# A two-layer decoder on one core: self-attention score groups started earlier, their row-maximum subtraction put on GpSimd, and three smaller moves

## What was changed

Four things change, all at the places shown below.

- Scan: for channel groups 1 to 3, delta times u is formed by GpSimd (`step_inputs`), ahead of its product of unit 14, instead of by DVE at the group's start.
- Expert network: the load of the second half's sorted rows is issued after two stored results, not three.
- Self-attention: PE's queue starts the scores of group 0 after two projections and the last expert job, those of group 1 after four; the second half's four projections are split in two pairs that stand among groups 2 and 3, and write other banks. For groups 2 to 7 GpSimd subtracts the row maximum (`below_top`), with two buffers for the maximum. The queues of ACT and DVE are reordered to match.
- The output bias is added on GpSimd in two halves, the first before the second gather and the second after group 5.

```diff
@@ -202,7 +202,7 @@
         a_pT = [view("C", 48 + 4 * i, [4, 2, 128]) for i in range(2)]
-        a_top = view("C", 56, [4, 4])
+        a_top = [view("C", 56, [4, 4]), view("C", 56.5, [4, 4])]
         a_den = view("C", 57, [NT, NH])
@@ -400,10 +400,10 @@
             load(a_bo, io["a_bo"].partition_broadcast(128), "ld_a")
-            for s in range(3):
+            for s in range(2):
                 store_result(s)
             sorted_rows(1)
-            for s in range(3, SORTED):
+            for s in range(2, SORTED):
                 store_result(s)
@@ -440,6 +440,14 @@
 
+            def step_inputs(k):
+                pool.wait_ge(sem("m_u"), k + 1)
+                pool.wait_ge(sem("m_delta"), k + 1)
+                pool.wait_ge(sem("m_pd"), len(SHARED) * k)
+                pool.wait_ge(sem("m_dbu"), own_products(DST * k - 1))
+                pool.tensor_tensor(m_du, m_delta[k % 2].rearrange("p b t -> p (b t)"), m_u[:, k, :], ALU.mult)\
+                    .then_inc(sem("m_du"), 1)
+
             def gate(k):
@@ -447,6 +455,8 @@
                 k, n = u // DST, u % DST
+                if n == DST - 2 and k < NK - 1:
+                    step_inputs(k + 1)
                 pool.wait_ge(sem("m_scan"), u + 1)
@@ -484,14 +494,26 @@
 
+            def out_bias(h):
+                pool.wait_ge(sem("ld_a"), 80)
+                pool.wait_ge(sem("ln_xn"), 3 * NT + 4 * (h + 1))
+                pool.tensor_tensor(x[:, 4 * h:4 * h + 4, :], x[:, 4 * h:4 * h + 4, :],
+                                   a_bo.unsqueeze(1).to_broadcast([128, 4, D]), ALU.add).then_inc(sem("a_bo"), 1)
+
+            def below_top(i):
+                pool.wait_ge(sem("a_top"), i + 1)
+                pool.tensor_tensor(a_t[i % 2], a_t[i % 2], a_top[i % 2].unsqueeze(3).to_broadcast([128, 4, 4, S]),
+                                   ALU.subtract).then_inc(sem("a_shift"), 1)
+
             scatter(0)
...
             gather(0)
+            out_bias(0)
             gather(1)
-            pool.wait_ge(sem("ld_a"), 80)
-            pool.wait_ge(sem("ln_xn"), 4 * NT)
-            pool.tensor_tensor(x[:, :, :], x[:, :, :], a_bo.unsqueeze(1).to_broadcast([128, NT, D]), ALU.add)\
-                .then_inc(sem("a_bo"), 1)
+            for i in range(2, 8):
+                below_top(i)
+                if i == 5:
+                    out_bias(1)
             pool.wait_ge(sem("t_ws"), 1)
@@ -800,7 +822,7 @@
                 act.wait_ge(sem("a_proj"), n + 1)
-                src, cs = ps[:, 4 + n if n < 4 else 6 + n % 2, :], slice(c * HALF, c * HALF + HALF)
+                src, cs = ps[:, 4 + n if n < 4 else 2 + n % 2, :], slice(c * HALF, c * HALF + HALF)
                 if is_k:
@@ -841,7 +863,7 @@
             ln_turned(2, 3)
-            act.wait_ge(sem("a_qb"), 1)
+            act.wait_ge(sem("x0_g"), 1)
             result(0)
@@ -869,23 +891,27 @@
             a_turned(0)
+            a_turned(1)
             ln_rstd(3, 2)
...
             a_exps(2)
-            a_turned(1)
             ln_turned(3, 2)
             ln_turned(3, 3)
+            a_turned(2)
+            projected(4)
+            projected(5)
             a_exps(3)
-            for n in range(4, 8):
-                projected(n)
-            a_turned(2)
+            a_turned(3)
+            projected(6)
+            projected(7)
             weight_sum(0)
-            for i in range(4, 8 + 1):
+            a_exps(4)
+            for i in range(5, 8 + 1):
                 if i < 8:
...
                 a_turned(i - 1)
-                if i <= 5:
-                    weight_sum(i - 3)
+                if i <= 6:
+                    weight_sum(i - 4)
                 if i == 6:
@@ -1414,12 +1440,12 @@
                 elif n < 6:
-                    pe.wait_ge(sem("a_pT"), n - 1)
+                    pe.wait_ge(sem("ln_T"), 4 * 3 + 4)
                 else:
...
                 for k in range(KH):
-                    last = pe.matmul(ps[:, 4 + n if n < 4 else 6 + n % 2, :], a_wqkv[:, k, col:col + 128],
+                    last = pe.matmul(ps[:, 4 + n if n < 4 else 2 + n % 2, :], a_wqkv[:, k, col:col + 128],
                                      xnT[:, k, HALF * c:HALF * c + HALF], start=(k == 0), stop=(k == KH - 1))
@@ -1435,12 +1461,10 @@
                 half, g = i // 4, i % 4
-                if i == 0:
-                    pe.wait_ge(sem("a_qk"), 4)
-                else:
+                if i % 2 == 0:
+                    pe.wait_ge(sem("a_qk"), i + 2)
+                if i:
                     pe.wait_ge(sem("a_t"), i)
-                if i == 4:
-                    pe.wait_ge(sem("a_qk"), 8)
                 for j in range(4):
@@ -1529,30 +1553,41 @@
             down_rows(JOBS - 1)
+            a_scores(0)
             a_project(2)
             a_project(3)
+            a_scores(1)
             pe.wait_ge(sem("f_act"), 2 * JOBS)
             a_values(0)
-            a_scores(0)
-            a_scores(1)
             pe.wait_ge(sem("a_qk"), 4)
             a_turn(0)
-            for i in range(2, 8 + 2):
+            a_scores(2)
+            a_context(0)
+            a_turn(1)
+            a_context(1)
+            a_scores(3)
+            pe.wait_ge(sem("f_y"), JOBS)
+            ln_turn(3, 2)
+            ln_turn(3, 3)
+            a_turn(2)
+            a_project(4)
+            a_project(5)
+            a_context(2)
+            a_scores(4)
+            a_turn(3)
+            a_project(6)
+            a_project(7)
+            a_context(3)
+            a_scores(5)
+            pe.wait_ge(sem("a_qk"), 8)
+            a_values(1)
+            a_turn(4)
+            for i in range(6, 8 + 2):
                 if i < 8:
...
                 a_context(i - 2)
-                if i == 3:
-                    pe.wait_ge(sem("ln_T"), 4 * 3 + 4)
-                    for n in range(4, 8):
-                        a_project(n)
-                    a_values(1)
-                    pe.wait_ge(sem("a_qk"), 8)
                 if i <= 8:
                     a_turn(i - 1)
-                if i == 2:
-                    pe.wait_ge(sem("f_y"), JOBS)
-                    ln_turn(3, 2)
-                    ln_turn(3, 3)
                 if i == 6:
@@ -1788,11 +1823,9 @@
                     dve.wait_ge(sem("m_delta"), k + 1)
-                    if k >= 1:
-                        dve.wait_ge(sem("m_scan"), u)
-                        dve.wait_ge(sem("m_pd"), len(SHARED) * k)
-                    dve.tensor_tensor(m_du, m_delta[k % 2].rearrange("p b t -> p (b t)"), m_u[:, k, :],
-                                      ALU.mult).then_inc(sem("m_du"), 1)
+                    if k == 0:
+                        dve.tensor_tensor(m_du, m_delta[0].rearrange("p b t -> p (b t)"), m_u[:, 0, :],
+                                          ALU.mult).then_inc(sem("m_du"), 1)
                     dve.wait_ge(sem("m_du"), k + 1)
@@ -1960,7 +1993,7 @@
                 last = dve.tensor_scalar(qb_half[:, e, :], qkb[:, 0:2], parity[:, e:e + 1], None, ALU.mult)
-            last.then_inc(sem("a_qb"), 1)
+            after(last)
             after(dve.tensor_tensor(g_col, gq_col, gk_col, ALU.mult))
@@ -1984,9 +2017,13 @@
                 dve.wait_ge(sem("a_t"), i + 1)
-                after(dve.tensor_reduce(a_top, t, AX.X, ALU.max))
-                dve.tensor_tensor(t, t, a_top.unsqueeze(3).to_broadcast([128, 4, 4, S]),
-                                  ALU.subtract).then_inc(sem("a_shift"), 1)
+                if i >= 2:
+                    dve.wait_ge(sem("a_shift"), i - 1)
+                dve.tensor_reduce(a_top[i % 2], t, AX.X, ALU.max).then_inc(sem("a_top"), 1)
+                if i < 2:
+                    dve.wait_ge(sem("a_top"), i + 1)
+                    dve.tensor_tensor(t, t, a_top[i % 2].unsqueeze(3).to_broadcast([128, 4, 4, S]),
+                                      ALU.subtract).then_inc(sem("a_shift"), 1)
 
@@ -2028,25 +2065,28 @@
             dve.wait_ge(sem("ld_a"), 80)
-            a_values(0)
             a_shifts(0)
             a_shifts(1)
-            a_sums(0)
+            a_values(0)
             add_back(1)
...
             ln_add(3, 3)
+            a_sums(0)
             a_shifts(2)
-            a_sums(1)
             ln_scale(3, 2)
             ln_scale(3, 3)
+            a_sums(1)
             a_shifts(3)
             a_sums(2)
+            a_shifts(4)
+            a_sums(3)
+            a_shifts(5)
             a_values(1)
-            for i in range(4, 8):
+            a_sums(4)
+            a_divide(0)
+            for i in range(6, 8):
                 a_shifts(i)
                 a_sums(i - 1)
-                if i == 5:
-                    a_divide(0)
             dve.wait_ge(sem("a_bo"), 1)
@@ -2066,6 +2106,7 @@
             dve.wait_ge(sem("x1_mask"), 1)
+            dve.wait_ge(sem("a_bo"), 2)
             ln_add(4, 2, sem("a_out"))
```

## The program it belongs to

```python
# layer 0, selective scan (512 channels, 16 states, per time step)
state = exp(delta * A) * state + (delta * u) * B      # delta*u is "m_du" in the kernel
y     = sum_over_states(state * C)
# layer 0, expert network: route every row to one of 2 experts, leaky relu, square, project
# layer 1, self-attention with a position bias (16 heads of width 16)
q, k, v = split(layernorm(x) @ Wqkv.T + b_qkv)
s   = q @ k.T / sqrt(16) + bias                       # 64 x 64 for each head and sequence, causal
p   = exp(s - max(s)) / sum(exp(s - max(s)))
x   = x + (p @ v) @ Wout.T + b_out                    # b_out is "a_bo" in the kernel
# layer 1 then: cross-attention, quantised feed-forward
```

## Where the time went without the edit

| what | value |
|---|---|
| time, median of 3 executions | 943.25 us (942.97 to 943.47) |
| profiled execution, its own time | 948.89 us |
| its span in the profile | 947.0 us |
| PE, DVE, ACT, POOL busy, share of the span | 87%, 59%, 46%, 31% |
| granted PE clock, mean of the span | 0.950 |
| 640 to 664 us: PE busy, DVE busy, PE clock | 15.24 us, 19.74 us, 0.58 |
| 680 to 708 us: PE busy, DVE busy, PE clock | 24.06 us, 26.16 us, 0.82 |
| 36 to 310 us (scan): DVE busy, POOL busy | 240.59 us, 208.19 us of 274 |

### One profiled run, no edit

The page is one execution under the profiler, slowest core; times in us unless marked ns, Lnnn a source line. Parts: engine busy times, 40 slices in busy tenths (PEclk is TensorE's granted clock), DMA queues, the critical chain, the costliest instruction groups (busy, mean ns, idle before and its releaser), DMA issues.

```text
span 947.0 us, 12500 instructions
## 1 busy us (share of the span) xinstructions
PE 827.5 (87%) x5077; PEld 509.5 (54%) x5082; DVE 554.3 (59%) x669; ACT 434.3 (46%) x650; POOL 296.5 (31%) x144
## 2 busy tenths in 40 slices
PE   6687797876989899999999998996899799989977
PEld 3233233322445456656666666665587466657755
DVE  3799899899983322233533443417592543564686
ACT  3773755635515555655554211233555222232465
POOL 0189899898850000000001010111008990000000
PEclk9899899998999999999999999995889999999989
DMA  9666656667984000000001031424000000000001
GB/s 299 169 178 177 177 160 186 165 178 188 246 242 174 5 1 1 1 1 1 1 1 52 0 117 39 172 90 173 2 3 1 1 1 1 1 1 1 1 1 45
DMA packets 26376, 77.02 MB, mean 81 GB/s; under 512 B 3568, under 2 KB 10480, under 8 KB 25072
## 3 DMA queue, kind: packets, MB, share of 16 engines
q1 hardware_dynamic: 25552, 74.13, 27.0%
q0 software_dynamic: 768, 2.10, 0.6%
HBM read 68.75 MB, written 7.08 MB: 80 GB/s over the span
## 4 chain that ended last, share of the span: by engine, by line
PE 55%; DVE 16%; DMA 9%; ACT 8%; issue 6%; POOL 6%; SPq 0%; POOLq 0%; DVEq 0%; ACTq 0%
PE ps L1254 11%; PE ps L1170 9%; DMA region_b<-m_rows 5%; PE ps L1217 4%; PE ps L1379 4%; PE ps L1353 3%; PE ps L1242 3%; DMA region_c<-m_rows 3%; POOL region_c L454 3%; PE ps L1175 2%; DVE region_c L1806 2%; DVE ps L1801 2%; POOL region_b L454 2%; PE ps L1059 2%; PE ps L1422 2%
## 5 line engine op out<-in xcount | busy, mean ns | idle before, releaser
L454 POOL TENSOR_TENSOR region_c<-region_c,region_b 128x1024 f32<-128x1024 f32 x42 | 102.8, 2456 | 58.4 <-DMA region_b<-m_rows 43.6
L1059 PE MATMUL ps<-region_c,ident 128*128 128x512 f32 x168 | 86.8, 644 | 18.7 <-POOL region_c L454 10.4
L1806 DVE TENSOR_TENSOR_SCAN region_c<-region_c,ps 128x1024 f32<-128x1024 f32 x43 | 97.8, 2283 | 1.9 <-ACT ps L625 0.7
L475 POOL DMA_INDIRECT f_in<-xn,f_row x8 | 8.0, 994 | 276.3 <-DVE f_row L1917 274.5
L1254 PE MATMUL ps<-region_c 128*128 128x256 f32 x384 | 90.4, 381 | 0.1
L1254 PEld LDWEIGHTS ps<-region_c 128*128 128x128 f32 x384 | 72.2, 190 | 24.8 <-issue 16.3
L1883 DVE COPY region_b<-ps 128x512 f32<-128x512 f32 x32 | 21.5, 690 | 84.1 <-PE ps L1228 84.0
L1801 DVE TENSOR_TENSOR ps<-ps,region_c 128x1024 f32<-128x1024 f32 x52 | 63.1, 1214 | 6.0 <-PE ps L1047 5.8
L1059 PEld LDWEIGHTS ps<-region_c,ident 128*128 128x128 f32 x168 | 32.7, 203 | 57.4 <-issue 34.6
L1170 PE MATMUL ps<-xnT,region_a 128*128 128x512 f32 x128 | 61.5, 602 | 0.8 <-ACT region_c L693 0.8
L1170 PE MATMUL ps<-xnT,region_c 128*128 128x512 f32 x128 | 58.6, 594 | 0.7 <-ACT region_c L721 0.7
(11 more groups left out here) (245 smaller groups left out, 1658.8 us busy)
## 6 DMA issues: line engine op xcount, KB each, us to landing
region_b<-m_rows SPq DMA_DIRECT2D x43, 512.0 KB, 5.2
region_c<-m_rows SPq DMA_DIRECT2D x21, 512.0 KB, 5.4
xn<-m_brows SPq DMA_DIRECT2D x12, 512.0 KB, 4.5
region_a<-in_x_wo SPq DMA_DIRECT2D x2, 2048.0 KB, 10.8
m_rows<-region_b SPq DMA_DIRECT2D x4, 512.0 KB, 6.1
region_a<-in_x_wq SPq DMA_DIRECT2D x8, 256.0 KB, 7.2
region_b<-in_f_fc SPq DMA_DIRECT2D x1, 2048.0 KB, 8.1
region_b<-in_f_proj SPq DMA_DIRECT2D x1, 2048.0 KB, 13.2
```

Of the source, the lines that this page charges most:

```text
L454: pool.tensor_tensor(m_hc[u % 3], m_h[u % 3], m_cb[u % 3], ALU.mult).then_inc(sem("m_hc"), 1)
L1059: last = pe.matmul(ps[:, 4 + c, :], ident[:, :], m_hc[u % 3][:, c * HALF:c * HALF + HALF], start=(n == 0), stop=(n == DST - 1))
L1806: dve.tensor_tensor_scan(m_h[u % 3], m_da[u % 3].rearrange("p b t -> p (b t)"), inputs(u), 0.0, ALU.mult, ALU.add).then_inc(sem("m_scan"), 1)
```

## Measured

Change in run time: -1.3%.

The changed kernel takes 930.31 us (median of 4 executions, 928.01 to 933.56); the kernel before takes 943.18 us beside it (942.97 to 943.47). The ratio is 0.9866 with a 95% interval of 0.9836 to 0.9896, so the kernel became 12.9 us faster.

What follows compares the result with a forecast made beforehand. Three things set the order: a transfer wait in the expert network, a chain through all engines in the self-attention, and DVE's product in the scan. 943.25 - 4 - 10 - 1.5 gave about 928 us, range 920 to 936.

Steps and rivals of the forecast that it cites:

- The expert network waits for the sorted rows, about 4 us: Expert network: loading sorted rows one stored result earlier removes PE's 2.78 us wait and the slow-clock stretch behind it, about 4 us.
- Group 0 starts 7 us earlier, so the second half's projections come about 8 us earlier: Self-attention: first scores move from 639.65 to 632.47, and second projections, begun at 664.21, come about 8 us earlier, filling gaps.
- DVE gives away six subtractions, 7 us, in a stretch where it was 26.16 of 28 us busy: Self-attention, 680 to 708 us: DVE sheds six 1.23 us subtractions, 7 us in all; GpSimd's latency overlaps the next group.
- TensorE becomes the limit, at a better clock: Self-attention: PE becomes the limit, at a better clock; no size of its own within the 10 us of overlapping gains.
- The scan gains 0.5 us at each of three group starts: Scan: DVE loses a 2.10 us product at three group starts, GpSimd's copy delays C loads; 0.5 us each, 1.5 in all.
- the self-attention's 10 us: Self-attention: one count of 10 us for overlapping gains from earlier scores and projections, DVE's lost subtractions and PE's better clock.
- The way to the other side: Self-attention and scan: strongest case against, serial GpSimd subtraction plus later C loads, ending near 947 us; slower given 0.04.
- GpSimd's longer subtraction in series for six groups: Self-attention, case against: subtraction 2 us longer in each of six groups, PE's fixed order waits for it, 12 us.
- Later C loads, 7 us over three scan boundaries: Scan, case against: later C loads cost 2.4 us at each of three scan boundaries, 7 us.

## Review

### Why the prediction was right, and where its sum was not

The measured gain is 12.9 us, inside the range forecast, and the sum of three terms (4 us in the expert network, 10 in the self-attention, 1.5 in the scan) was 2.6 us too large. The main cause of the gain is the new order of TensorE's queue in the self-attention. The stretch from its first projection to the first matmuls of the cross-attention took 82.6, 84.4 and 83.7 us in three traces with the old order and 74.6, 74.5, 75.1 and 73.8 us in four with the new one. Starting the first scores early is not enough: with them kept and the rest put back (the second half's projections in one block again, and the queues behind them in their old order) the stretch took 82.7 us, and the kernel 936.8 us, where a kernel with the whole new order and one further move in ScalarE's queue took 930.2 us beside it. Most of the difference lies between the start of those projections and the last scores: 31.3 to 32.7 us in four traces with one block, 22.5 to 23.0 us in four with two pairs. Whether the split would do as much without the early scores was not run.

- **The expert network waits for the sorted rows, about 4 us: right.** With that load moved alone, its stretch went from 53.92 to 49.24 us, 4.68 us. The wait of 2.78 us is gone, and the product behind it takes 3.62 us, not 5.13. That run's time, 940.2 us beside 943.8, is too noisy to show it by itself.
- **Group 0 starts 7 us earlier, so the second half's projections come about 8 us earlier: the start is right, the rest is not.** The scores start 7.1 us earlier against the first projection, but TensorE's queue then needs the second half's normalised rows, and these wait for the gathered results of the last expert job (DVE stood 3.24 us for that transfer). They come 2.2 us earlier, no more, and the projections 4.5 us. With the early scores alone TensorE stood 9.73 us there.
- **DVE gives away six subtractions, 7 us, in a stretch where it was 26.16 of 28 us busy: this step failed.** Putting the subtraction back on DVE left the stretch at 74.5 us and the kernel at 929.6 us; putting it on GpSimd alone in the old order left 83.7 us and 943.1 us. So taking that load from DVE gained nothing in either order, in spite of a busy share of 93% in the old one. In the old order the result agrees with a limit by the chain of one group through all engines: GpSimd takes 1.90 us where DVE takes 1.23, and TensorE's wait for the context of group 3 grew from 2.69 to 3.42 us, by about that difference. In the new order DVE has idle time of 4.83 and 3.04 us in front of groups 4 and 5. The Trainium skill (Perfetto Trace Analysis, Optimizing Scalar/DVE Operations) warns that moving work between these two engines might not help, since they share a read port; here the outcome agrees, but the idle rows of DVE explain it without the port.
- **TensorE becomes the limit, at a better clock: right, and this is the gain.** From the start of the second half's projections to the last scores the changed kernel takes 22.7 us with TensorE busy for 21.9 of them and a granted clock of 0.97; before it took 31.3 us with TensorE busy for 28.6 at 0.78, and with the projections in one block 32.7 us with 28.2 at 0.81. TensorE was busy most of the time before, too. What the new order takes away is 1.9 us of standing and, for the larger part, the slow rows: before, TensorE stood 2.69 us for one group and then ran 9.3 us at a granted clock of 0.50, the lower of its two levels, a set of scores in 2.04 us and not 1.21. With projections between the groups it never stands for more than 0.81 us there. The sum did not have that 5.1 us go back in the last window, where TensorE stands again (clock 0.81, before 1.00).
- **The scan gains 0.5 us at each of three group starts: the size was not settled.** A group start gains 0.93 us of the 2.10 us product, since DVE then waits 1.42 us for TensorE. In the changed kernel's own trace nearly all is lost again by the sixth unit (74.40 us over the three starts against 74.68 before); in three other traces of the same scan 3.4 to 4.8 us stay, against four with DVE's product. The runs' medians, 930.3 us with GpSimd's product and 930.7 us with DVE's, are too close to decide.

That the self-attention's 10 us came near the 8.0 us measured is in part luck: it was one figure for three gains, of which DVE's relief was worth nothing, the earlier start 2.2 us up to the second half's rows, and TensorE's fuller queue at a better clock, which had no figure of its own, the rest.

The way to the other side that was named had two parts. GpSimd's longer subtraction in series for six groups did not show as a loss in the new order (74.6 us with it, 74.5 without). Later C loads, 7 us over three scan boundaries, did not show either: the three group starts took 71.0 to 74.4 us with GpSimd's product and 74.7 to 75.8 us with DVE's.

### What to carry to other kernels

A stage that goes through several engines need not get faster when work is taken from the busiest of the helpers; look at what its idle rows wait for, and undo one part at a time, since here the conspicuous parts of the change (the early scores, the engine swap) were worth nothing alone. Independent work for TensorE was worth most here in small pieces between the steps of a chain: it filled the waits, and the pieces around it ran at a granted clock of 0.97 and not 0.78. Starting a stage early gains only up to the next input that is not earlier, so follow that input back before counting the microseconds.

### What the runs showed of the hardware

The scaling of the second half's rows on DVE, four instructions from SBUF to SBUF, took 2.96 us while GpSimd's subtraction of 2.00 us ran beside it, and 1.38 us in the run with the subtraction on DVE. The Trainium skill (SBUF — State Buffer, SBUF: two separate sides) says that the port pair which the two engines share is held for a whole instruction, by a GpSimd instruction or by a DVE instruction in a mode that uses both ports or with two inputs in SBUF, and that the other blocks meanwhile; the trace agrees: three of the four instructions took 0.40 us and one 1.99 us, which holds the whole loss of 1.58 us. That the scaling ran in such a mode is not shown by the trace. Not every DVE instruction pays: a sum over rows from SBUF, which started 0.16 us ahead of another subtraction of 1.90 us, kept its 1.21 us, and a bias add, which reads one operand from PSUM, kept 1.22 us beside one.

GpSimd's subtraction with a broadcast maximum took 1.90 us (2.00 us beside that scaling), less than its 2.40 us mean for a product of two full 128x1024 tiles; the estimate from the latter was 2.4 to 3.4 us.

Whether the scan keeps DVE's gain goes with TensorE's granted clock: at the same place of the scan the accumulation took 3.01 us in one trace and 1.88 us in another of the same code, with mean clocks of 0.86 and 0.93 over the 25 us around it, and DVE's wait was 3.25 and 1.82 us. What made the clock differ was not tested.
